# Layernorm scalars made for two units at a time, and three small sums moved to VectorE, in a graph layer with a 30-step feed-forward

### Which function is being tuned?

```python
# N = 12500 rows of 256, 200000 edges sorted by dst
xn = layernorm(x)
agg = segment_sum((xn @ W_gnn)[src] * edge_weight[:, None], dst)   # per node
x = x + relu(agg) + linear_attention(xn)                           # 4 heads
h = layernorm(x)
for _ in range(30):                                                # the feed-forward
    h = h + 0.01 * tanh(h)
    h = h * sigmoid(h)
    h = layernorm(h) * ln_w + ln_b
    h = h @ W.T + b
x = x + h
```

### Which lines change?

Variance, power and shift are made once for units 2k and 2k+1 together (8 columns in place of 4). VectorE makes both variances behind the statistics of the odd unit; GpSimd takes the power in the same slot; VectorE makes the shift at the head of the next (even) slot. Three sums of the graph part, which GpSimd made from copies by ScalarE, are made by VectorE from PSUM, without the copies. GpSimd norms one tile of an even unit and two of an odd unit in the first four rounds (one of every unit before), three and two in the last round (two of every unit before).

```diff
-BY_ACT = {True: (0, 1, 2), False: (0, 1)}
-BY_POOL = {True: (3,), False: (2, 3)}
+BY_POOL = {True: ((3,), (2, 3)), False: ((1, 2, 3), (2, 3))}
...
+def by_pool(more, n):
+    return BY_POOL[more][n % 2] if unit_tiles(n) == QT else ()
...
 # GpSimd
-            def f_rstd(n, q):
...
-                rstd(rs[q][0:R, 0:tiles], ve[q][0:R, 0:tiles], tiles, "variance", n + 1, "rstd")
+            def f_rstd(k):
+                rstd(both(pair_rs, k), both(pair_ve, k), unit_tiles(2 * k) + unit_tiles(2 * k + 1), "variance", k + 1, "rstd")
...
             def f_norm(n, q, tiles):
...
-                pool.wait_ge(S("shifts"), n + 1)
+                pool.wait_ge(S("shifts"), n // 2 + 1)
...
             def f_trip(t, h, r, u, end, g, xx, last):
                 for s in range(SLOTS):
...
                     if not (last and s + 2 >= SLOTS):
-                        f_norm(n + 2, (s + 2) % QUADS, BY_POOL[xx])
-                    if not (last and s + 3 >= SLOTS):
-                        f_rstd(n + 3, (s + 3) % QUADS)
+                        f_norm(n + 2, (s + 2) % QUADS, by_pool(xx, n + 2))
+                    if n % 2 and not (last and s + 4 >= SLOTS):
+                        f_rstd((n + 3) // 2)
...
 # VectorE
+            def x_sum(i, e, use):
...
+                v.tensor_tensor(x_1[0:R], XB[0:R, 0:D], g_out[e][0:R], ALU.add).then_inc(S("x_summed"), 1)
...
             def f_stats(n, q):
                 dve.wait_ge(S("silu_done"), n + 1)
-                quad_stats(q, lane(T, q, unit_tiles(n)), unit_tiles(n), "stats")
-                if n < LAST_ROUND:
-                    quad_var(q, unit_tiles(n), "stats", n + 1, "variance")
+                quad_stats(of_pair(pair_st, n), lane(T, q, unit_tiles(n)), unit_tiles(n), "stats")
+                if n % 2:
+                    dve.wait_ge(S("stats"), n + 1)
+                    v.tensor_scalar(both(pair_ve, n // 2), both(pair_st, n // 2)[:, :, 2], 1.0 / D, EPS, ALU.mult, ALU.add).then_inc(S("variance"), 1)
...
             def f_trip(t, h, r, u, end, g, xx, last):
...
+                    if n % 2 == 0 and not (last and s + 2 >= SLOTS):
+                        f_shift((n + 2) // 2)
                     if not (last and s + 1 >= SLOTS):
                         f_low(n + 1, 1 - b)
...
+                    if xx and s == B_TAIL:
+                        g_copy(t * 2 + (EARLY_G - 1))
...
+                    if xx and s == B_TAIL + 3:
+                        g_read(t * 2 + (EARLY_G - 1), xb_use(t, 1), g_x[0:R], g_out[1][0:R])
...
-                    if not (last and s + 3 >= SLOTS):
-                        f_shift(n + 3, (s + 3) % QUADS)
                     if not (last and s + 4 >= SLOTS):
                         f_stats(n + 4, (s + 4) % QUADS)
```

More of the change, by code:

```diff
@@ L146 @@
 START_SHIFT, START_TRANSPOSE = 114, 116
-START_RSTD = (330, 333, 336)
+START_RSTD = (333, 339)
 START_NORM = (337, 339)
@@ L152 @@
 X_AT = (0, 6)
-BY_ACT = {True: (0, 1, 2), False: (0, 1)}
-BY_POOL = {True: (3,), False: (2, 3)}
-BY_ACT_HALF = (0, 1)
+BY_POOL = {True: ((3,), (2, 3)), False: ((1, 2, 3), (2, 3))}
+PAIRS = 3
 def gathered_in(j):
@@ L185, in unit_tiles, with of_pair, both, by_act @@
     return FIRST_ROUND % QT if n < TRIPS * SLOTS and n % QUADS == QUADS - 1 else QT
+def of_pair(t, n):
+    at = QT if n % 2 else QT - unit_tiles(n)
+    return t[n // 2 % PAIRS][0:R, at:at + unit_tiles(n)]
+def both(t, k):
+    return t[k % PAIRS][0:R, QT - unit_tiles(2 * k):QT + unit_tiles(2 * k + 1)]
+def by_pool(more, n):
+    return BY_POOL[more][n % 2] if unit_tiles(n) == QT else ()
+def by_act(more, n):
+    return [t for t in range(unit_tiles(n)) if t not in by_pool(more, n)]
 def norms_by_pool(n):
@@ L315, in build @@
         g_agg = sb("g_agg", [128, D])
-        g_c = sb("g_c", [128, D])
-        g_r = sb("g_r", [128, D])
-        x_r = sb("x_r", [128, D])
         g_out = [sb(f"g_out{e}", [128, D]) for e in range(2)]
@@ L348, in build @@
         sh = [sb(f"sh{q}", [128, QT]) for q in range(QUADS)]
+        pair_st = [sb(f"pair_st{k}", [128, 2 * QT, 3]) for k in range(PAIRS)]
+        pair_ve = [sb(f"pair_ve{k}", [128, 2 * QT]) for k in range(PAIRS)]
+        pair_rs = [sb(f"pair_rs{k}", [128, 2 * QT]) for k in range(PAIRS)]
+        pair_sh = [sb(f"pair_sh{k}", [128, 2 * QT]) for k in range(PAIRS)]
         a_st = [sb(f"a_st{b}", [128, A_DEEP, 3]) for b in range(A_RING)]
@@ L631, in gather_uncovered @@
                                             compute_op=ALU.add).then_inc(S("u_added"), 16)
[L633 to L650, removed]
             def x_rstd(i):
                 rstd(x_rs[0:R], x_ve[0:R], 1, "x_variance", i + 1, "x_rstd")
-            def f_rstd(n, q):
[L657 to L660, removed]
-                rstd(rs[q][0:R, 0:tiles], ve[q][0:R, 0:tiles], tiles, "variance", n + 1, "rstd")
+            def f_rstd(k):
+                rstd(both(pair_rs, k), both(pair_ve, k), unit_tiles(2 * k) + unit_tiles(2 * k + 1), "variance", k + 1, "rstd")
             def f_norm(n, q, tiles):
-                if unit_tiles(n) < QT:
+                if not tiles:
                     return
-                pool.wait_ge(S("shifts"), n + 1)
+                pool.wait_ge(S("shifts"), n // 2 + 1)
                 for t in tiles:
-                    last = pool.tensor_scalar(T[0:R, q * QT + t, :], T[0:R, q * QT + t, :], rs[q][0:R, t:t + 1], sh[q][0:R, t:t + 1], ALU.mult, ALU.add)
+                    last = pool.tensor_scalar(T[0:R, q * QT + t, :], T[0:R, q * QT + t, :], of_pair(pair_rs, n)[:, t:t + 1], of_pair(pair_sh, n)[:, t:t + 1], ALU.mult, ALU.add)
                 last.then_inc(S("normed_by_pool"), 1)
@@ L682, in _ @@
                         rstd(rs[q][0:R, 0:quad_tiles(q)], ve[q][0:R, 0:quad_tiles(q)], quad_tiles(q), "early_variance", q + 1, "early_rstd")
-                for n in range(3):
-                    if i == START_RSTD[n]:
-                        f_rstd(n, n)
                 for n in range(2):
                     if i == START_NORM[n]:
-                        f_norm(n, n, BY_POOL[True])
+                        f_norm(n, n, by_pool(True, n))
+                for k in range(2):
+                    if i == START_RSTD[k]:
+                        f_rstd(k)
             def f_trip(t, h, r, u, end, g, xx, last):
@@ L698, in f_trip @@
                             gather(t * 2 + (EARLY_G + 1), i, second_tile[-1] if i == second_tile[0] else None)
[L699 to L706, removed]
                     for e in range(2):
-                        if xx and s == X_AT[e] + 2:
-                            x_sum(t * 2 + e, e)
                         if xx and s == X_AT[e] + 4:
@@ L769, in xb_copy @@
                 nc.scalar.activation(xb_t[:].rearrange("p b r -> p (b r)"), XB[:, 0:2 * R], ACT.Copy, bias=1.0 if raised else 0.0).then_inc(S("xb_copied"), 1)
[L771 to L784, removed]
             def early_norm(q):
@@ L814, in norm @@
             def norm(n, q, tiles):
-                act.wait_ge(S("shifts"), n + 1)
-                for t in tiles if unit_tiles(n) == QT else BY_ACT_HALF:
-                    last = nc.scalar.activation(T[0:R, q * QT + t, :], T[0:R, q * QT + t, :], ACT.Identity, bias=sh[q][0:R, t:t + 1], scale=rs[q][0:R, t:t + 1])
+                act.wait_ge(S("shifts"), n // 2 + 1)
+                for t in tiles:
+                    last = nc.scalar.activation(T[0:R, q * QT + t, :], T[0:R, q * QT + t, :], ACT.Identity, bias=of_pair(pair_sh, n)[:, t:t + 1], scale=of_pair(pair_rs, n)[:, t:t + 1])
                 last.then_inc(S("normed"), 1)
@@ L903, in _ @@
                     if s == START_SHIFT + n + 1:
-                        norm(n, n, BY_ACT[True])
+                        norm(n, n, by_act(True, n))
                 if s == START_TRANSPOSE + 1:
@@ L912, in f_trip @@
                     n = t * SLOTS + s
[L913 to L916, removed]
                     if not (last and s + 1 >= SLOTS):
                         copy_t(n + 1, (h + s + 1) % 2, n)
-                    if not (last and s + 2 >= SLOTS):
[L920 to L928, removed]
+                    if xx and s == X_AT[0] + 1:
+                        xb_copy(xb_use(t, 0), True)
+                    if xx and s == B_TAIL + 2:
+                        xb_copy(xb_use(t, 1), False)
+                    if xx and s == X_AT[1] + 1:
+                        xb_copy(xb_use(t, 2), True)
+                    if g and s == A_TAIL + 2:
+                        xb_copy(xb_use(t, 3), False)
+                    if not (last and s + 2 >= SLOTS):
+                        norm(n + 2, (s + 2) % QUADS, by_act(xx, n + 2))
                     if not (last and s + 4 >= SLOTS):
@@ L936, in f_trip @@
                         tanh(n + QUADS, s % QUADS, (h + s) % 2)
[L937 to L944, removed]
             trips_of_f(act, f_trip)
@@ L1219, in mix_fold @@
```

(49 more changed lines are left out.)

### Where does the old version spend its time?

How to read it: one execution, slowest core, us unless ns; L and a number is a source line. 1 busy time by engine, 2 the same in 40 slices (tenths; PEclk the granted TensorE clock), 3 DMA queues, 4 the chain that set the end, 5 groups by cost and what they waited for, 6 DMA issues and landing times.

```text
span 4136.1 us, 82979 instructions
## 1 busy us (share of the span) xinstructions
PE 3671.5 (89%) x30416; PEld 3259.4 (79%) x30416; DVE 3529.0 (85%) x5836; ACT 3420.6 (83%) x5133; POOL 3234.6 (78%) x3829
## 2 busy tenths in 40 slices
PE   0788869989888999999899999999999999999999
PEld 0565548778777888888788888888888888899999
DVE  6777668888888888888888888888888888999998
ACT  3333268888888998998898989988989999999998
POOL 4677788888888888888888888888888886555555
PEclk9999989999999999999999999999999999999999
DMA  8555322222223222222322222223222222100000
GB/s 290 167 158 149 112 84 77 81 78 81 78 80 97 80 82 73 83 81 78 98 80 79 77 79 83 75 84 99 76 78 82 76 78 55 53 1 1 1 1 26
DMA packets 215585, 340.33 MB, mean 82 GB/s; under 512 B 79352, under 2 KB 152694, under 8 KB 215186
## 3 DMA queue, kind: packets, MB, share of 16 engines
q0 software_dynamic: 80960, 219.99, 18.6%
q1 hardware_dynamic: 120126, 83.28, 6.9%
q10 hardware_dynamic: 14100, 31.75, 2.3%
HBM read 298.20 MB, written 36.65 MB: 81 GB/s over the span
## 4 chain that ended last, share of the span: by engine, by line
PE 39%; DVE 31%; ACT 13%; POOL 10%; issue 5%; DMA 1%; ACTq 0%; DVEq 0%; POOLq 0%; SPq 0%
PE MM L1515 22%; PE TR L1507 9%; DVE st L1241 9%; DVE v_low L1281 8%; DVE T L1266 6%; POOL gat_even L614 5%; ACT T L812 4%; PE AGG L1421 3%; ACT T L817 3%; ACT v_high L826 3%; DVE hot L1149 2%; DVE ve L1246 2%; DVE hot L1146 2%; POOL rs L582 2%; POOL gat_odd L614 2%
## 5 line engine op out<-in xcount | busy, mean ns | idle before, releaser
L614 POOL DMA_INDIRECT gat_even<-xn_d,src_cur x1496 | 1509.6, 1009 | 398.6 <-issue 367.1
L1515 PE MATMUL MM<-w_high,v_high 128*128 128x256 f32 x5880 | 1738.8, 296 | 0.0
L1515 PE MATMUL MM<-w_low,v_high 128*128 128x256 f32 x5880 | 1675.7, 285 | 0.0
L1515 PE MATMUL MM<-w_high,v_low 128*128 128x256 f32 x5880 | 1673.4, 285 | 0.0
L1241 DVE BATCH_NORM_STATS2 st<-T 128x6 f32<-128x512 f32 x1470 | 971.9, 702 | 265.8 <-ACT T L812 256.1
L1515 PEld LDWEIGHTS MM<-w_high,v_high 128*128 128x128 f32 x5880 | 1140.8, 194 | 0.0
L1515 PEld LDWEIGHTS MM<-w_low,v_high 128*128 128x128 f32 x5880 | 1139.4, 194 | 0.0
L1515 PEld LDWEIGHTS MM<-w_high,v_low 128*128 128x128 f32 x5880 | 1138.6, 194 | 0.0
L817 ACT ACTIVATE T<-T,sh,rs 128x256 f32<-128x256 f32 x2072 | 1096.2, 595 | 26.7 <-DVE sh L1251 26.7
L1507 PE MATMUL TR<-ident,T 128*128 128x128 f32 x5916 | 813.3, 280 | 270.3 <-DVE v_low L1281 237.9
L1507 PEld LDWEIGHTS TR<-ident,T 128*128 128x128 f32 x5916 | 644.5, 142 | 475.4 <-DVE v_low L1281 374.9
(11 more groups left out here) (206 smaller groups left out, 2688.3 us busy)
## 6 DMA issues: line engine op xcount, KB each, us to landing
gat_even<-xn_d,src_cur POOLq DMA_INDIRECT x1496
a_x<-in_x SPq DMA_DIRECT2D x24, 512.0 KB, 7.5
xn_d<-a_x ACTq DMA_DIRECT2D x24, 512.0 KB, 4.1
out_rows<-x_cur SPq DMA_DIRECT2D x23, 512.0 KB
a_x<-xn_d ACTq DMA_DIRECT2D x20, 512.0 KB, 3.9
x_n<-xn_d SPq DMA_DIRECT2D x80, 128.0 KB, 2.4
x_d<-x SPq DMA_DIRECT2D x80, 128.0 KB
x_cur<-x_d SPq DMA_DIRECT2D x20, 512.0 KB, 4.0
```

The lines of the kernel that those rows point to most:

```text
L614: pool.indirect_dma_start(gat[gathered_in(j)][c][:], None, xn_d, bass.IndirectOffsetOnAxis(ap=src_cur[j % 2][:, c:c + 1], axis=0)).then_in ...
L1515: last = mm(MM[b][0:R, t // 2, t % 2 * D:(t % 2 + 1) * D], rows_, w, start=k == 0, stop=k == len(products) - 1)
```

### What were the times without the change?

| | before |
|---|---|
| time, median of 3 runs | 4138.05 us |
| profiled execution: its own time / its span | 4137.96 us / 4136.1 us |
| busy in the span: TensorE, VectorE, ScalarE, GpSimd | 3671.5, 3529.0, 3420.6, 3234.6 us |
| busy in 2060 to 2790 us (730 us, middle rounds): same order | 678.74, 642.28, 658.07, 614.23 us |
| busy in 3600 to 4100 us (500 us, last round): same order | 491.44, 467.17, 487.92, 294.30 us |
| units (`v_high` copies) in 3600 to 4100 us | 129 |
| middle rounds: GpSimd power on 128x1 elements | 585 ns |
| middle rounds: ScalarE reads of PSUM for the small sums (`x_r`, `g_r`, `g_c`) | 388, 387, 384 ns, 48 of each in 1800 us |
| last round: variance and shift of one unit | 199 ns on GpSimd, 155 ns on VectorE |

### What was predicted before the run?

The prediction took a two-slot loop through the shared scalars to bound the kernel. It added 114 us for the last round and 260 us for the middle rounds to 4138 us, about 4510 us, range 4360 to 4630.

### Faster or slower?

The kernel now needs 14.0% more time.

With the change the kernel takes 4715.24 us (median of 8 runs, 4712.44 to 4721.02) against 4137.23 us before (8 runs): a ratio of 1.140, 95% interval 1.1387 to 1.1412. It is 578 us slower, 14%.

A forecast was written before the change was run, and what follows sets the result against it.

The forecast's parts named there:

- a loop closed by the shared scalars: Two slots from shift through norms, transposes, copy, silu, statistics, variance and power to the next shift, with nothing overlapping.
- The change takes work away: ScalarE loses half a norm a unit and six 387 ns reads a trip; GpSimd loses six sums and half its powers.
- The last round, forecast at 9.3 us for two units: Last round: loop with three GpSimd norms, 4.67 us a unit, 0.77 more, times some 148 units, +114 us.
- the term for the middle rounds: Middle rounds: loop with gathers takes 11.0 us, 5.5 a unit against 5.03, over some 580 units, +260 us.
- the mean of 2.27: Middle rounds: average number of even-slot gathers between GpSimd's power and norm, 1.27 us each with gap, 2.9 us.
- the unit count: Middle rounds: some 580 units charged with the longer loop, allowing for the first round's short units.
- The way to the other side: Middle rounds: loop under 10 us, TensorE's 4.7 us a unit sets the pace, about 4000 us; chance of faster 0.09.

### Why the direction was right and the size too small

The prediction said slower, 4510 us (4360 to 4630); measured were 4715 us, from 4137 before. The main cause is the one that it named, a loop closed by the shared scalars (variance, power and shift made for two units at once), and it was undersized: a turn of the loop in the middle rounds took 11.6 us where 11.0 were forecast.

- **Main cause: the shared scalars close a loop of two slots.** The shift of a pair waits for the statistics of the pair's odd unit; those wait, in ScalarE's program order, for the copy of the even unit of the pair before; and that waits for that unit's norm, which needs the shift just before. With variance, power and shift made for every unit again, and everything else of the change kept, the kernel took 4080 us: the sharing costs 635 us. With the sharing put alone into the kernel before, it took 5047 us, 910 more than before; so the price of the sharing depends on what else stands in the loop's queues, and the moved sums and the other split of norms, worth 57 us without it, are worth 332 us with it (5047 less 4715).
- **"The change takes work away" was right, and worth 57 us.** The moved sums and the other split of norms, without the sharing, bring 4137 down to 4080 us. The forecast counted six sums a trip less on GpSimd, but without the sharing GpSimd's work did not fall: in the same 1800 us of the middle rounds it is 4.32 us a unit (1570.94 us for 364 units), against 4.24 before (1517.29 us for 358), since the added norms take about as much as the sums did, 0.3 us a unit. ScalarE's fell from 4.52 to 4.20 us a unit, and what shrank is waiting: VectorE's statistics waited 60.5 us for ScalarE's silu in 1800 us where they had waited 161.7, and GpSimd's power 1.8 us where it had waited 51.9. How the 57 us split between the sums and the norms was not run.
- **The last round, forecast at 9.3 us for two units, took 9.5.** Nearly every term was right: the power on eight columns takes 1.64 us there (estimated 1.6), the three norms 1.64 (1.67), the transposes 1.08 (1.11). The hand-overs add up to 0.45 us in place of 0.3. Forecast was +114 us (4.67 less 3.88 is 0.79 a unit, not the 0.77 that was used, which would have made it +117), measured (4.76 less 3.88) times 150, +133 us.
- **The step that failed is the term for the middle rounds: 11.0 us for two units.** A turn of the loop (two units) with two gathers in it takes 10.66 us, and the same sum with two gathers in place of the mean of 2.27 gives 10.6; so the loop itself was sized rightly. But the mean turn took 11.6 us (1800 us for 155 powers). Over 15 pairs in a row, power starts at 2199.54 and 2374.48 us, eight turns took 10.66 to 11.22 us and seven 12.10 to 13.35. All 15 together stand 15.0 us above 15 plain turns; the third gather of four slots, which had been counted, is 5.1 us of that. The other 9.9 us had no term in the prediction, and it gave no reason for putting them at nothing: its list held the pieces of the loop alone. What stands in program order in front of a piece lengthens the turn too: by the chain of waits, VectorE's work for the graph part (one-hot weights, statistics of a row tile) in front of the pair's statistics makes some 3.8 us; the transposes slowed by TensorE's clock (below), some 2.7; GpSimd's small power and ScalarE's small copies, some 1.8; the rest mostly longer gathers.
- **In the time, the middle rounds hold nearly the whole miss of 205 us.** Measured are 600 units times (5.79 less 5.03), 456 us, against the 260 forecast. Of these 196 us the longer turn makes 180 (580 units times 0.31) and the unit count 15: the prediction charged 580 units, to allow for short units in the first round, but in 600 to 1400 us, most of that round, a unit took 5.56 us for 4.82 before, 0.74 more, nearly as elsewhere. The last round adds 19 us.
- **That GpSimd issues the gathers of a slot between the power and the norm that the transposes need was right.** With GpSimd's norms put ahead of the gathers and nothing else altered, the kernel took 4401 us, 314 less. The Trainium skill says, in "PSUM — Partial Sum Buffer", section "Engine vs sequencer instructions", that the queues of ScalarE, VectorE and GpSimdE are strict FIFO. The trace agrees: with the shift done at 2212.34 us, ScalarE began its norms of the same unit at 2212.37, while GpSimd's norm of 0.56 us stood behind two gathers until 2214.68, 2.55 us after the power.
- **The way to the other side did not come.** It said that if the loop stays under 10 us a turn, the relief of ScalarE and GpSimd lets TensorE's 4.7 us a unit set the middle rounds, for about 4000 us. The shortest of those 15 turns took 10.66 us. With GpSimd's norms put ahead of the gathers, a turn without a gather on its chain took 9.8 us, by the way through ScalarE's queue: norm 1.58, silu 0.95, 0.8 us of a tanh up to the start of the copy, copy 1.00, norm 0.98, silu 0.96, statistics 1.32, then variance, power and shift. But a turn with three gathers took 11.1, the mean was 10.5 against 10.06 for two units before, and the kernel took 4401 us.
- One half of a tip of the Trainium skill fits this case, and the other half tempts to the change: "Perfetto Trace Analysis", section "Optimizing Scalar/DVE Operations", says of ScalarE and VectorE that grouping into larger operations can improve throughput if the engine is saturated, and that breaking instructions up may let work finish sooner where they are not saturated but leave gaps on other engines. The runs show both: one variance of eight columns on VectorE (0.17 us) is cheaper than two of four (2 times 0.28), and so is one power on GpSimd, of which that section does not speak (1.67 us for 2 times 1.07); VectorE is busy for 75% of the changed kernel, and the kernel with scalars of four columns is 635 us faster.

### What carries over to other kernels?

Before work of two stages is batched, count the slots from the batch's last input to its first user on every engine, in program order, and add up one turn of the loop that this closes: turn divided by the units in it is a floor, whatever the busy shares say. Put what the loop waits for ahead of what nobody waits for in an in-order queue; here that order alone was worth 314 us. And when you size such a loop, add what stands in front of its pieces in each queue in some slots, not only the pieces.

### What did the runs show of the hardware?

TensorE's clock fell inside the loop and made it longer. The changed kernel by stretches (window, length, busy us and instructions of PE, PEld, DVE, ACT, POOL, then granted clock, DMA share, GB/s):

```profile
2231.50:2238.50 7.00, 2.76 (x27) 2.14 (x25) 6.19 (x12) 3.93 (x6) 5.72 (x5) 0.99 0.18 42
2238.50:2241.50 3.00, 2.97 (x14) 3.00 (x15) 1.25 (x2) 0.93 (x2) 2.62 (x4) 0.50 0.31 90
```

The transposes of the same time in its timeline (start, us, engine, what, idle before and who ended it):

```profile
2238.53 1.94 PE L1483 MATMUL TR<-ident,T 128*128 128x128 f32 x8 [4.28 <-POOL T L666]
...
2243.76 1.04 PE L1483 MATMUL TR<-ident,T 128*128 128x128 f32 x8
```

TensorE had stood idle for 4.28 us, waiting for GpSimd's norm behind three gathers; then the granted clock was 0.50, the lower level of 1.2 GHz, and the eight transposes took 1.94 us in place of 1.04. They lie on the loop, so the wait was paid for a second time. The same is seen at 2334.03 us (1.94 us after 3.26 us of idle time, granted clock 0.50), but not in every turn, and the length of the idle time alone does not tell: after 2.46 us of it, at 2368.71 us, the transposes took 1.06 us at a granted clock of 1.00, and after 1.84 us of it, in the last round at 4306.51 us, they took 1.71 us at 0.58. The granted clock of the whole run is 0.944, against 0.974 before and 0.978 with the scalars made unit by unit.

The power on GpSimd grows with its columns: 0.58 us for one, 1.01 to 1.07 for four, 1.64 to 1.67 for eight, on 128 partitions. An indirect gather keeps GpSimd for 1.0 us and the next one follows after about 0.3 us.
